# A decoder layer's graph attention: unscaled exponentials turned by a diagonal of reciprocals

**Trace summary.** How to read it: one execution, slowest core, us unless ns; L and a number is a source line. 1 busy time by engine, 2 the same in 40 slices (tenths; PEclk the granted TensorE clock), 3 DMA queues, 4 the chain that set the end, 5 groups by cost and what they waited for, 6 DMA issues and landing times.

```text
span 601.8 us, 12518 instructions
## 1 busy us (share of the span) xinstructions
PE 439.6 (73%) x4016; PEld 286.8 (48%) x4036; DVE 400.9 (67%) x1068; ACT 322.4 (54%) x800; POOL 266.6 (44%) x326
## 2 busy tenths in 40 slices
PE   8787877697676887669966755564249999999940
PEld 4422343244443554434544434333138778878820
DVE  5979447547689768997567978862836556556526
ACT  1302421276266994558848686753317565565524
POOL 7000000148267575656657979996411122122114
PEclk9957899599786999878977575766559999999985
DMA  8431100172004887700007500001555666666424
GB/s 234 116 87 55 43 3 1 26 186 73 31 2 134 246 239 210 229 2 1 3 2 254 166 1 26 10 1 37 193 192 214 244 235 246 224 229 248 172 75 160
DMA packets 42872, 72.97 MB, mean 121 GB/s; under 512 B 4788, under 2 KB 35332, under 8 KB 39492
## 3 DMA queue, kind: packets, MB, share of 16 engines
q1 hardware_dynamic: 40152, 66.68, 35.0%
q0 software_dynamic: 1872, 5.13, 2.4%
q10 hardware_dynamic: 804, 0.60, 0.3%
HBM read 30.49 MB, written 17.65 MB: 80 GB/s over the span
## 4 chain that ended last, share of the span: by engine, by line
PE 41%; DVE 19%; POOL 12%; ACT 10%; DMA 7%; issue 6%; another core or an unknown queue 1%; SPq 1%; ACTq 1%; POOLq 0%; DVEq 0%
PE ps L1639 10%; POOL work L626 7%; DVE w L964 6%; PE ps L1652 5%; PE ps L1414 5%; ACT w L739 4%; POOL grv L623 3%; PE ps L1654 3%; PE ps L1432 2%; ACT work L755 2%; DVE work L1051 2%; PE ps L1488 2%; POOL x_rows L615 2%; DVE work L1058 2%; PE ps L1458 1%
## 5 line engine op out<-in xcount | busy, mean ns | idle before, releaser
L626 POOL TENSOR_SCALAR work<-work,grv 128x256 f32<-128x256 f32 x128 | 139.9, 1104 | 6.3
L964 DVE TENSOR_REDUCE w<-ps 128x2 f32<-128x512 f32 (+1 forms) x96 | 63.4, 687 | 38.2 <-PE ps L1348 32.8
L623 POOL TENSOR_TENSOR grv<-psums,mone 128x2 f32<-128x2 f32 x64 | 52.9, 826 | 67.6 <-ACT work L755 67.4
L1488 PE MATMUL ps<-ident,work 128*128 128x128 f32 x256 | 52.1, 339 | 36.7 <-POOL work L626 31.5
L871 ACT ACTIVATE work<-ps,b1T 128x128 f32<-128x128 f32 x184 | 52.2, 366 | 44.0 <-PE ps L1639 43.2
L739 ACT ACTIVATE w<-ps 128x512 f32<-128x512 f32 x96 | 54.2, 604 | 35.7 <-remote 13.1
L1051 DVE SCALAR_TENSOR_TENSOR work<-ps,sself,work 128x256 f32<-128x256 f32 x128 | 55.7, 476 | 26.5 <-ACT work L749 26.1
L764 ACT ACTIVATE work<-ps 128x512 f32<-128x512 f32 x64 | 38.4, 600 | 52.7 <-PE ps L1488 52.6
L755 ACT ACTIVATE work<-work,mx 128x256 f32<-128x256 f32 x128 | 63.8, 506 | 4.9 <-DVE mx L1058 4.9
L1652 PE MATMUL ps<-w,work 128*128 x184 | 61.0, 379 | 0.2 <-DVE work L1231 0.2
L1231 DVE TENSOR_TENSOR work<-work 128x512 f16<-128x512 f32 x46 | 31.7, 692 | 42.7 <-ACT work L876 42.7
(11 more groups left out here) (195 smaller groups left out, 912.9 us busy)
## 6 DMA issues: line engine op xcount, KB each, us to landing
w<-in_w SPq DMA_DIRECT2D x14, 1024.0 KB, 8.1
KS<-w SPq DMA_DIRECT2D x12, 1024.0 KB
work<-w SPq DMA_DIRECT2D x11, 1024.0 KB, 4.6
x_rows<-zero SPq DMA_DIRECT2D x8, 1161.0 KB, 10.9
work<-x_rows SPq DMA_DIRECT2D x23, 129.0 KB, 2.1
work<-in_w SPq DMA_DIRECT2D x2, 1024.0 KB, 6.8
w<-y_rows SPq DMA_DIRECT2D x8, 256.0 KB, 4.5
q_parts<-w SPq DMA_DIRECT2D x8, 192.0 KB, 2.9
```

Source lines behind the costliest of these rows:

```text
L623: nc.gpsimd.tensor_tensor(grv[:, n % 2, :], psums[:, n % RING, :], mone[:, :], ALU.pow).then_inc(recip_ready, 1)
L626: ins = nc.gpsimd.tensor_scalar(es[:, n % RING, i, :], es[:, n % RING, i, :], grv[:, n % 2, i:i + 1], None, ALU.mult)
L964: nc.vector.tensor_reduce(o, ps[:, s_bank(b, k), :].rearrange("p (h j) -> p h j", h=w), AX.X, ALU.max, negate=True).then_inc(s_free, 1)
L1488: ins = nc.tensor.transpose(ps[:, pb_bank("p", n), c0:c0 + 128], es[:, n % RING, i, 128 * jt:128 * jt + 128], ident[:, :])
```

**Old kernel.**

| | before |
|---|---|
| median of three runs (us) | 602.75 (601.22 to 604.63) |
| the profiled execution: its own time, its span (us) | 603.85, 601.8 |
| busy PE / VectorE / ScalarE / GpSimd (us) | 439.6 / 400.9 / 322.4 / 266.6 |
| mean granted clock of PE | 0.817 |
| chain that ended last: PE, VectorE, GpSimd, ScalarE | 41%, 19%, 12%, 10% |

**Computes.**

```python
def gat_layer(x, adj, W, a_self, a_neigh, b):          # N=256, 8 heads, 4 batches, 2 layers
    feat = jnp.einsum('nf,hfo->hno', x, W)
    e = attn_self[:, :, None] + attn_neigh[:, None, :]
    e = leaky_relu(e, 0.2) + MASK_VAL * (1.0 - adj)[None]
    alpha = jax.nn.softmax(e, axis=-1)                 # [8, 256, 256]
    out = jnp.einsum('hnm,hmo->hno', alpha, feat) + b[:, None, :]
    ...
x = _layernorm(x + attention(x));  x = _layernorm(x + graph(ctx, x));  x = _layernorm(x + experts(x))
```

**Patch.** GpSimd now multiplies the 128x128 identity, not the exponentials, by each head's reciprocals, which gives a diagonal matrix. PE replaces each transpose against the identity by a matmul against that diagonal, so the block is turned and scaled at once. The diagonals go through four slots, in rows of `x2e` for units below 40 and in one half of `KS` from then on, so GpSimd also waits for the turn of unit n - 4 (`pt_full`), and at unit 40 for the last score tile of the causal attention (`t_full`).

```diff
+LATE = 40
...
+        late_diag = KS[:, 1].rearrange("p a g n -> p (a g n)").bitcast(F32).rearrange("p (r i c) -> p r i c", r=4, i=2)
+
+        def diag(n):
+
+            if n < LATE:
+                return x2e[:, 4 + n % 4, 0:D].rearrange("p (i c) -> p i c", i=2)
+            return late_diag[:, n % 4]
...
                 pool.wait_ge(p_ready, n + 1)
                 wait(pool, p_scaled, n - 1)
+                wait(pool, pt_full, n - 3)
+                if n == LATE:
+                    pool.wait_ge(t_full, B * HKV * SLOTS)
                 nc.gpsimd.tensor_tensor(grv[:, n % 2, :], psums[:, n % RING, :], mone[:, :], ALU.pow).then_inc(recip_ready, 1)
                 pool.wait_ge(recip_ready, n + 1)
                 for i in range(2):
-                    ins = nc.gpsimd.tensor_scalar(es[:, n % RING, i, :], es[:, n % RING, i, :], grv[:, n % 2, i:i + 1], None, ALU.mult)
+                    ins = nc.gpsimd.tensor_scalar(diag(n)[:, i, :], ident[:, :], grv[:, n % 2, i:i + 1], None, ALU.mult)
                 ins.then_inc(p_scaled, 1)
...
                         c0 = 256 * i + 128 * jt
-                        ins = nc.tensor.transpose(ps[:, pb_bank("p", n), c0:c0 + 128], es[:, n % RING, i, 128 * jt:128 * jt + 128],
-                                                  ident[:, :])
+                        ins = nc.tensor.matmul(ps[:, pb_bank("p", n), c0:c0 + 128], es[:, n % RING, i, 128 * jt:128 * jt + 128],
+                                               diag(n)[:, i, :], start=True, stop=True)
                 ins.then_inc(pt_full, 1)
```

**Effect.** Change in run time: -1.1%.

| | before | after |
|---|---|---|
| median (us) | 603.69 (601.22 to 605.18, 4 runs) | 596.86 (596.32 to 599.05, 4 runs) |
| ratio, 95% interval | | 0.9886 (0.9862 to 0.9911) |
| span of the profiled execution (us) | 601.8 | 595.3 |
| start of the reciprocals of unit 35 / of unit 63, the last (us) | 297.5 / 408.2 | 302.5 / 403.5 |
| mean granted clock of PE | 0.817 | 0.858 |

The page of the kernel after, from top to bottom: the span, the busy times of the engines, the chain that ended last by line, and the groups of the graph units' reciprocals (L635), multiplies (L638, two rows since the diagonals have two homes) and turns (L1500, likewise). They answer to the earlier trace rows.

A forecast was written before the change was run, and what follows sets the result against it. The prediction took GpSimd to set the pace of the late graph units, with the earlier chain mostly over VectorE, ScalarE and PE. It summed 602.75 - 12 + 5 = 596 us, with a range of 586 to 607.

The forecast's parts named there:

- 12 us removed: Late graph units: halved GpSimd multiplies save some 17 us, counted as 12 because VectorE stands close behind.
- 5 us added: PE's turns in the graph units: doubled turns counted as 5 us added, mostly between 200 and 320 us.
- GpSimd sets the pace late: Near the end of the graph units GpSimd sets the pace; earlier it has slack.
- The 45 us: Chain of waits from 150 to 440 us: scaling line L626 holds 15.5%, some 45 of 290 us.
- The size of a multiply: GpSimd multiply of 128 columns: about 580 ns against 920 for 256, saving 0.7 us per unit.
- 17 us of saved work: GpSimd's multiplies in the chain: 38% of 45 us saved, some 17 us, if nothing else takes over.
- 6.5 us of room: Window from 360 to 390 us: VectorE is busy 23.5 of 30 us, so at most 6.5 can go.
- a shrinking wait for GpSimd: PE's turns: doubling L1488 would add about 9 us on the chain, but the wait for GpSimd shrinks.
- The turn doubles, 52 us of work: PE's turns: two matmuls per f32 product double each turn, 52.1 us over all units, 0.8 us each.
- A busier PE may be granted more clock: PE from 360 to 390 us: a busier PE may be granted more than the 0.61 clock.
- the prediction's candidate: Late graph units: VectorE, busy 23.5 of 30 us from 360 to 390, stands close behind GpSimd.

**Why the prediction was right.**

The prediction of 596 us, with a range of 586 to 607, met 596.86. Both terms of its sum, 12 us removed and 5 us added, were found, each in the stage it was put in. That they came out so close is in part luck: the 12 rested on a wrong reason, and the 5 was a count that wasn't worked out.

**The main cause** is the halved GpSimd multiply in the late ones of the 64 graph units (from unit 36 on, when the causal attention is done), where GpSimd set the pace. With the shorter multiplies alone, and PE transposing as before, the kernel took 590.4 us against 603.4: 13.0 us less. The dearer turns (a unit's four blocks, now products and no longer transposes) take half of it back: with real matmuls alone, and GpSimd as before, it took 610.1 us, 6.7 us more. The two sum to -6.4 us; the whole change measured -6.8 (ratio 0.9886, 0.9862 to 0.9911).

**GpSimd sets the pace late.** The prediction said so from GpSimd's share of the chain of waits, and that early it has slack. The 45 us that it read there for the multiplies lie in the late units: they hold 50.0% of the 90 us from 322 to 412. With the halved multiplies alone the early units gained 1.7 us up to unit 35 and the later ones 10.3 us.

**The size of a multiply.** It was put at 580 ns by interpolation between 234 ns for two columns and 920 ns for 256. The trace shows a median of 610 ns, and of 930 before: 0.64 us saved per unit rather than 0.7. By the busy time of all 64 units it is 0.71 us (139.9 against 94.4 us), as predicted.

**12 us removed.** With the whole change it was 9.7 us between units 35 and 63, and another 1.8 us from there to the end; with the shorter multiplies alone 13.0 us in all. The prediction had reckoned 17 us of saved work in the chain and cut them to 12, since VectorE, busy for 23.5 of 30 us, stood close behind; how 6.5 us of room there make 12 us in all it didn't say. The cut came out right, its reason did not: it is not VectorE that came next. After the change GpSimd still holds 40% of the late chain, PE's turns and its products with the features 21%, ScalarE's exponentials and its splits of the experts' weights 14%, and no line of VectorE is among the twelve largest. With the shorter multiplies alone three lines of VectorE come in, with 3.9, 2.9 and 2.4% of units 40 to 63, and GpSimd still holds 36%.

**5 us added, mostly early.** It was 5.0 us by unit 35 with the whole change, of which 1.2 us stood at unit 16 (205 us), so most of it arose between 200 and 320 us, as predicted. With the matmuls alone it was 5.6 us by unit 35, 5.0 us at the last unit and 6.7 us in the whole time. That PE's turn costs so little late the forecast had in part, as a shrinking wait for GpSimd: there PE waited 31.5 us for GpSimd before, so a longer turn only fills a wait as long as GpSimd is the pace.

**The turn doubles, 52 us of work.** This size was off, without harm. The counts did double, from 256 to 512 instructions, but busy time rose by 33.7 us (52.1 to 85.8) and not by 52. Consecutive records overlap, so that twice the records don't take twice the time: one turn of 0.60 us became 1.06 at the full clock. That is 0.46 us per unit there, not 0.8. The Trainium skill, FP8 and Floating Point Precision, in TensorE Precision Notes, says that a true FP32 product takes four passes through the array; the trace shows two matmul records per product and a turn 1.8 times as long as transposes, which neither confirms nor excludes that count.

**A busier PE may be granted more clock.** In the window that the prediction named, 360 to 390 us, it was 0.63 instead of 0.61, though PE was busy for 24.15 us instead of 17.13. From 322 to 360 us it was 0.80 instead of 0.62, and over units 40 to 63 0.75 instead of 0.62. But it isn't the cause of the gain. With the matmuls alone the clock from 322 to 360 us rose just as far (0.82), and the stretch from unit 35 to unit 63 gained 0.6 us; with the shorter multiplies alone it stayed at 0.63, and the gain was whole (10.3 us). What the higher clock may have done is to keep the dearer turns cheap in the late units; no run parts the two.

**What stays open.** The halves by engine sum up, the halves by time don't quite. With the change from unit 40 on the kernel took 595.3 us (8.1 less), with the change up to unit 39 it took 610.6 (7.2 more), which sums to -0.9 us where the whole change has -6.8. At the start of the last unit the sum is -3.2 us against -4.7. Most of what is missing lies outside the units, in the profiled executions. With the change up to unit 39 the first unit is 1.6 us late before any edited instruction has run; without these 1.6 us the sum at the last unit is -4.8 against -4.7. And the expert stage, which no edit touches, took 155.6 us before and 155.7 with the whole change, but 157.6 with the change from unit 40 on and 156.8 with the change up to unit 39; in these two PE waited once for an expert's weights, for 1.6 and 1.2 us, where the longest such wait was 0.8 and 0.7 us in the other two. What causes these shifts, and whether the other executions have them, isn't known. So keeping the transposes in the early units of the changed kernel brought its last unit some 4.6 us forward, and the whole only 1.6 us (595.3 against 596.9); the intervals of the two ratios overlap (0.9831 to 0.9885 and 0.9862 to 0.9911), so that last gain isn't shown.

**What to carry to other kernels.**

When work moves from one engine to another, price it stage by stage: here the same edit lost 5 us in the early units, whose chain the longer turns of PE made longer, and won 10 us in the late ones, where the giving engine set the pace. Saved work in a stage counts only until other engines take the chain over; which engine does, a busy share alone didn't tell here: the prediction's candidate was VectorE, and PE and ScalarE came. And a scaling folded into a transpose wasn't free in f32: the product took twice as many PE instructions as the transpose, and 1.8 times its time at the full clock.

**What the runs showed of the hardware.**

A GpSimd instruction stands nearly still while VectorE runs a weight split (the low half of an expert's weights, from two SBUF inputs of 128x2048, f32 and f16). In the timeline of the kernel after (start, length, engine, line, what), the reciprocals of two columns take 2.51 us instead of 0.72, and end 0.57 us after the split does:

```profile
389.14 2.37 DVE L964 SCALAR_TENSOR_TENSOR w<-w 128x2048 f16<-128x2048 f32 x1
389.57 2.51 POOL L635 TENSOR_TENSOR grv<-psums,mone 128x2 f32<-128x2 f32 x1
```

In the kernel before the same split stretched a pair of multiplies from 1.84 to 4.12 us:

```profile
379.10 4.12 POOL L626 TENSOR_SCALAR work<-work,grv 128x256 f32<-128x256 f32 x2
...
380.22 2.29 DVE L952 SCALAR_TENSOR_TENSOR w<-w 128x2048 f16<-128x2048 f32 x1
```

The late units hold six such splits. Before the change each held GpSimd up by 1.7 to 2.4 us, counted from its undisturbed times; after it five still did, by 1.4 to 2.3 us, and one by 0.3 us. So most of this loss was out of reach of this change. The Trainium skill, GPSIMD Engine Reference, in Key points, says that GpSimd shares its SBUF interfaces with VectorE and contends with VectorE instructions that have two SBUF inputs; these rows agree.

PE's granted clock was higher where the turns were matmuls. Over units 40 to 63, from the first unit's reciprocals to the last's, its mean was 0.62 before and 0.66 with transposes and short multiplies, but 0.72 with the matmuls alone and 0.75 with the whole change. With the change up to unit 39, and so transposes in these units, it was 0.62; with the change from unit 40 on 0.73. The matmuls are also twice as many instructions, and no run parts the two. In a short window the order can be another: from 360 to 390 us the clock was 0.67 with transposes and short multiplies, and 0.63 with the whole change.
